# Node stage with four buffers, a fifth of the gathers moved to the edge stage, and index lists copied early, in a graph network kernel

## The chip, the cores and the metric

The kernel runs on one core of a Trainium2 chip. The metric is the device time of one execution in microseconds (us). Engines: TensorE (PE; its weight loads are PEld), VectorE (DVE), ScalarE (ACT), GpSimd (POOL) and SyncE (SP, which here only issues DMAs). POOL issues the indirect DMAs (gathers and scatters of rows by a list of indices).

## The reference

A graph with N = 50000 nodes and E = 25000 edges (sorted by their destination `dst`), 96 features per node. All is in fp32.

```python
h = relu(layernorm(x))
for l in 0, 1:                                   # attention over edges and a loop at every node
    out = gat_layer(h, src, dst, W[l], ...)      # 4 heads, softmax over the edges of a dst, mean of the heads
    h = relu(batchnorm(out)) + h
x = x + h
h = relu(layernorm(x))
m = h[src] + edge_attr
aggr = segment_sum(m, dst)
out = (1 + eps) * h + relu(aggr @ W1 + b1) @ W2 + b2
return x + out
```

## The kernel before

**Tiles and stages.** Nodes and edges go in 20 chunks (`CHUNKS`): 2500 nodes or 1250 edges each, laid out as 125 partitions (`P`) by 20 (`TILES`) or 10 (`ET`) rows of 96 floats. One gather fetches 125 rows of 384 B by one column of indices, so a chunk of edges takes 10 gathers per list. The stages run one after the other, with a barrier of all engines between them: `prepare` (lists of indices turned into columns `src_i`, `dst_i`, `tail_i` of 200 columns); `first_layer`; `edge_softmax`, `aggregate` and `batch_norm` of layer 0; `second_layer`; the same three of layer 1; `third_nodes` (the node stage); `third_edges` (the edge stage). Each engine has a program of its own per stage; all order is written out by hand with semaphores, and `over_chunks` (L54) unrolls four chunks and loops over the rest. Nothing plans the order.

**Index lists.** In each stage that gathers or scatters, POOL copies a chunk's columns of indices into `index[b]` (two buffers), waits for that copy, and issues the chunk's indirect DMAs, each with `index[b][:, j]`. Before it overwrites `index[b]` it waits until the DMAs of the chunk two back have landed. This stands in `first_layer` (L453 to L464; two lists, 20 gathers per chunk from `x` into `pairs`), `aggregate` (L822 to L832; 10 scatters per chunk, each behind a wait for ACT's `out_evac`), `second_layer` (L1112 to L1121), `third_nodes` (L1242 to L1250) and `third_edges` (L1443 to L1454; 10 scatters per chunk into the output, behind two waits for DVE's `final_ready`).

**Node stage** (`third_nodes`, L1186). Per chunk: SP loads `resT` (96 x 2500, L1223) and `xrow` (125 x 1920); PE projects `resT` (L1260); ACT applies batch norm and relu into `actT` (L1293); DVE adds it to `resT` (L1329); PE turns it back (L1271); DVE adds `xrow` (L1311) and makes the statistics (L327); ACT normalises (L359); DVE makes the result in two instructions (L1320, L1323); SP stores it. DVE works on chunk c (addition), c-1 (rows) and c-2 (result) in one turn. Beside that, POOL gathers the rows of `out_rows` at the edges' sources into `src_row` (L1249), and SP stores them to `src_rows` in DRAM (L1218), for the edge stage. All tiles have two buffers. SP's turn for chunk c is, in this order: load `resT` once chunk c-2 is turned back, load `xrow` once chunk c-2 is summed, store the gathered rows of chunk c-1 (behind a wait for their gathers, L1216), store the result of chunk c-3.

**Edge stage** (`third_edges`, L1346). SP loads per chunk the gathered source rows (`src_rows`) and the destinations' rows (`out_pairs`) into `row`, and `resT`, `xrow`, `msg` and the list of destinations. PE turns the rows (L1471), and five turns later DVE writes the result `final` (L1667), which POOL scatters into the output (L1452). `dma_rows` (L301) issues each transfer of rows as two DMAs, of 112 and 13 partitions.

## Time and profile before

| what | value |
|---|---|
| median of 3 runs | 3139.43 us (3119.61 to 3149.52) |
| the profiled execution | 3136.21 us, its span 3134.4 us |
| mean granted TensorE clock, of full speed | 0.779 |
| busy PE / DVE / ACT / POOL | 69% / 65% / 44% / 61% |
| DMA | 561.84 MB, mean 179 GB/s |

Times in the rows are us from the start of the span unless marked ns. A group of instructions is given as: line, engine, operation, output <- inputs, count, busy time in all, mean ns of one, idle time of the engine just before them and what ended it. "issue" is idle time for which the profile shows nothing that was waited for. In rows of stretches, behind the busy times of the engines, stand the granted TensorE clock, the mean busy share of the 16 DMA engines and GB/s.

### The profile page before, as it was taken

To read this page: it belongs to the slowest core of one execution; us is meant where nothing else is said; L and a number is where in the kernel's file an instruction comes from. 1 tells how busy PE (TensorE), PEld (TensorE's weight loads), DVE (VectorE), ACT (ScalarE), POOL (GpSimd) and SP (SyncE) were. 2 spreads that over 40 slices of the span, in tenths; PEclk is the share of its full clock that TensorE was granted. 3 is DMA by queue.
4 is the path that set the end of the run, shared out by engine and by line. 5 is a ranking of instruction groups with operands and counts; after the bars stand their busy time and mean duration, and the time that the engine had idled before them with its cause. 6 is when DMAs were issued, how large, how long until landed. Compare 5 with 4: busy or idle time off the path is not lost. (4 is left out here: it accounts for less than half of the span.)

```text
span 3134.4 us, 47046 instructions
## 1 busy us (share of the span) xinstructions
PE 2152.2 (69%) x11550; PEld 1667.0 (53%) x11550; DVE 2048.7 (65%) x5545; ACT 1386.0 (44%) x3843; POOL 1901.4 (61%) x1547
## 2 busy tenths in 40 slices
PE   1676666556999954887776599996545442589984
PEld 1566565554666644777765366664322221466762
DVE  6656565647999954222223799996667675599891
ACT  1222222224666611434443466662155554477671
POOL 6777777713777614766551277672388884067777
PEclk9665666667999987766676799998866665588797
DMA  4767676753444478999998344446878885999971
GB/s 107 194 176 192 177 197 172 197 160 98 132 127 139 117 190 202 275 280 283 281 276 244 85 136 135 137 126 158 193 183 201 196 194 142 220 222 219 220 164 24
DMA packets 200685, 561.84 MB, mean 179 GB/s; under 512 B 110325, under 2 KB 117718, under 8 KB 181396
## 3 DMA queue, kind: packets, MB, share of 16 engines
q1 hardware_dynamic: 108846, 496.96, 58.8%
q0 software_dynamic: 89600, 62.77, 10.0%
q10 hardware_dynamic: 2150, 1.09, 0.1%
q8 instruction: 35, 0.57, 0.1%
q14 instruction: 54, 0.44, 0.0%
HBM read 353.99 MB, written 220.80 MB: 183 GB/s over the span
## 5 line engine op out<-in xcount | busy, mean ns | idle before, releaser
L830 POOL DMA_INDIRECT out_rows<-aggr_out_row,aggr_index x400 | 505.4, 1264 | 255.4 <-issue 159.5
L463 POOL DMA_INDIRECT first_pairs<-in_x,first_index x400 | 487.1, 1218 | 134.9 <-issue 117.0
L924 ACT ACTIVATE aggr_prod<-aggr_dst_v,aggr_alpha_c 125x96 f32<-125x96 f32 x1600 | 413.4, 341 | 291.9 <-PE aggr_dst_v L957 287.9
L1452 POOL DMA_INDIRECT out<-edges_final,edges_index x200 | 277.9, 1389 | 188.4 <-issue 167.9
L954 PE MATMUL aggr_src_v<-all_w_heads,aggr_xT 125*125 125x384 f32 x800 | 337.1, 503 | 19.0 <-DMA aggr_xT<-pairT 16.6
L1249 POOL DMA_INDIRECT nodes_src_row<-out_rows,nodes_index x200 | 302.9, 1514 | 73.7 <-issue 55.3
L1120 POOL DMA_INDIRECT second_row_edge<-out_rows,second_index x200 | 284.3, 1421 | 73.7 <-issue 55.6
L957 PE MATMUL aggr_dst_v<-all_w_heads,aggr_xT 125*125 125x384 f32 x800 | 326.0, 490 | 0.0
L1260 PE MATMUL nodes_dense<-nodes_resT,all_w_bar 96*96 96x500 f32 x200 | 143.2, 889 | 198.9 <-DMA nodes_resT<-x1T 198.9
L1172 DVE TENSOR_TENSOR second_resT_node<-second_resT_node,second_actT_node 96x2500 f32<-96x2500 f32 x20 | 55.2, 2758 | 302.0 <-ACT second_actT_node L1149 302.0
L886 DVE TENSOR_TENSOR aggr_prod<-aggr_src_v,aggr_alpha_c 125x384 f32<-125x384 f32 x400 | 222.5, 556 | 45.3 <-PE aggr_src_v L954 21.7
L570 PE MATMUL first_turned<-all_eye,first_norm_node 125*96 125x125 f32 x400 | 97.0, 410 | 221.8 <-DVE first_norm_node L368 220.5
L943 PEld LDWEIGHTS aggr_sums<-aggr_part,aggr_same 125*125 125x125 f32 x800 | 142.8, 187 | 163.9 <-DVE aggr_part L866 86.7
L853 DVE TENSOR_TENSOR aggr_prod<-aggr_prod 125x384 f32<-125x384 f32 x400 | 219.9, 550 | 0.5 <-ACT aggr_prod L924 0.5
L327 DVE BATCH_NORM_STATS2 first_ln_edge_half<-first_pairs 125x6 f32<-125x96 f32 x400 | 65.8, 243 | 222.5 <-DMA first_pairs<-in_x,first_index 222.5
L957 PEld LDWEIGHTS aggr_dst_v<-all_w_heads,aggr_xT 125*125 125x125 f32 x800 | 151.4, 189 | 109.2 <-issue 2.5
L570 PEld LDWEIGHTS first_turned<-all_eye,first_norm_node 125*96 125x96 f32 x400 | 64.2, 185 | 254.4 <-issue 189.3
L1260 PEld LDWEIGHTS nodes_dense<-nodes_resT,all_w_bar 96*96 96x96 f32 x200 | 48.1, 252 | 281.3 <-issue 247.9
L943 PE MATMUL aggr_sums<-aggr_part,aggr_same 125*125 125x96 f32 x800 | 150.7, 270 | 29.6 <-DVE aggr_part L866 29.6
L1024 DVE BATCH_NORM_STATS2 norm_stats<-norm_turned 96x500 f32 (+1 forms) x200 | 121.6, 668 | 71.6 <-PE norm_turned L1008 71.3
L1008 PE MATMUL norm_turned<-all_eye,norm_row 125*96 125x125 f32 x800 | 99.5, 283 | 86.9 <-DMA norm_row<-out_rows 71.6
L946 PE MATMUL aggr_sums<-aggr_out_row,aggr_carry 125*125 125x96 f32 x800 | 153.2, 273 | 0.4
(247 smaller groups left out, 5375.3 us busy)
## 6 DMA issues: line engine op xcount, KB each, us to landing
aggr_xT<-pairT SPq DMA_DIRECT2D x40, 937.5 KB
norm_row<-out_rows SPq DMA_DIRECT2D x40, 840.0 KB
aggr_dst_row<-in_dst SPq DMA_DIRECT2D x40, 610.4 KB
h0T<-first_normT_node SPq DMA_DIRECT2D x20, 937.5 KB, 8.9
pairT<-first_normT_edge SPq DMA_DIRECT2D x20, 937.5 KB, 13.1
second_resT_node<-h0T SPq DMA_DIRECT2D x20, 937.5 KB
second_resT_edge<-pairT SPq DMA_DIRECT2D x20, 937.5 KB
x1T<-second_resT_node SPq DMA_DIRECT2D x20, 937.5 KB
```

The lines of the kernel that those rows point to most:

```text
L463: pool.indirect_dma_start(pairs[b][:, j, :], None, A["x"], bass.IndirectOffsetOnAxis(index[b][:, j:j + 1], 0)).then_inc(gathered[b], 16)
L830: pool.indirect_dma_start(K.out[l][:, :], bass.IndirectOffsetOnAxis(index[b][:, j:j + 1], 0), out_row[b][:, j, :], None, bounds_check=N - ...
L853: nc.vector.tensor_tensor(prod[q][:, 0:H, :], prod[q][:, 0:H, :], prod[q][:, H:2 * H, :], ALU.add).then_inc(halved, 1)
L886: nc.vector.tensor_tensor(prod[q][:, 0:H, :], src_v[s][0:P, 0:V].rearrange("p (h f) -> p h f", h=H), bc(alpha[b][:, 0:H, j].unsqueeze(2), ...
L924: last = nc.scalar.activation(prod[q][:, H + h, :], dst_v[s][0:P, h * D:(h + 1) * D], ACT.Copy, scale=alpha[b][:, H + h, j:j + 1])
L943: nc.tensor.matmul(sums[s][0:P, 0:D], lhsT=same[b][:, j, :], rhs=part[q][:, :], start=True, stop=False)
L954: nc.tensor.matmul(src_v[s][0:P, 0:V], lhsT=xT[b][:, j * P:(j + 1) * P], rhs=K.w[l][:, :], start=True, stop=True).then_inc(src_done, 1)
L957: nc.tensor.matmul(dst_v[s][0:P, 0:V], lhsT=xT[b][:, (ET + j) * P:(ET + j + 1) * P], rhs=K.w[l][:, :], start=True, stop=True).then_inc(dst ...
L1120: pool.indirect_dma_start(row[EDGE][b][:, j, :], None, K.out[0][:, :], bass.IndirectOffsetOnAxis(index[b][:, j:j + 1], 0)).then_inc(gather ...
L1249: pool.indirect_dma_start(src_row[b][:, j, :], None, K.out[1][:, :], bass.IndirectOffsetOnAxis(index[b][:, j:j + 1], 0)).then_inc(gathered ...
L1260: nc.tensor.matmul(dense[g % 4][0:D, 0:TG * P], lhsT=K.w_bar[1][:, :], rhs=resT[b][:, g * TG * P:(g + 1) * TG * P], start=True, stop=True) ...
L1452: pool.indirect_dma_start(K.y[:, :], bass.IndirectOffsetOnAxis(index[p][:, j:j + 1], 0), final[p][:, j, :], None, bounds_check=N - 1, oob_ ...
```

## The change

Three things. (1) `index` of the next chunk is copied while two indirect DMAs of the present chunk are still to be issued (`AHEAD = 2`), in all five places; the lists are ten columns longer, so that the copy behind the last chunk finds columns to read. (2) The node stage has four buffers (`DEEP`) of `resT`, `xrow`, `final`, `src_row` and `index`; loads wait for chunk c-4; results are stored six chunks behind the loads, and gathered rows are stored in four of five turns. (3) The source rows of the last four chunks (`LATE`) are no longer gathered in the node stage, stored and loaded again, but gathered into SBUF (`late_row`) at the start of the edge stage.

```diff
+AHEAD = 2
+LATE, DEEP = 4, 4
+EARLY = CHUNKS - LATE
...
-def over_chunks(eng, body, buffers=2):
+def over_chunks(eng, body, buffers=2, stop=CHUNKS):
     for c in range(4):
         body(c, c % buffers, c // buffers)
-    with eng.Fori(4 // buffers, CHUNKS // buffers) as i:
+    with eng.Fori(4 // buffers, stop // buffers) as i:
...
@@ prepare, VectorE @@
+            for ids in (K.src_i, K.dst_i, K.tail_i):
+                nc.vector.memset(ids[:, EDGE_TILES:EDGE_TILES + ET], 0).then_inc(made, 1)
...
@@ first_layer, GpSimd @@
+            def list_rows(c, b):
+                pool.tensor_copy(index[b][:, 0:ET], K.src_i[:, bass.ds(c * ET, ET)]).then_inc(index_ready, 1)
+                pool.tensor_copy(index[b][:, ET:TILES], K.dst_i[:, bass.ds(c * ET, ET)]).then_inc(index_ready, 1)
+
             def body(c, b, i):
                 wait(pool, ln[EDGE].normed, c * GROUPS - GROUPS)
                 wait(pool, raw_stored[b], i * 32)
-                wait(pool, gathered[b], i * (16 * TILES))
                 pool.sem_inc(pool_go, 1)
-                pool.tensor_copy(index[b][:, 0:ET], K.src_i[:, bass.ds(c * ET, ET)]).then_inc(index_ready, 1)
-                pool.tensor_copy(index[b][:, ET:TILES], K.dst_i[:, bass.ds(c * ET, ET)]).then_inc(index_ready, 1)
                 pool.wait_ge(index_ready, c * 2 + 2)
                 pool.sem_inc(pool_go, 1)
                 for j in range(TILES):
+                    if j == TILES - AHEAD:
+                        wait(pool, gathered[1 - b], (i if b else i - 1) * (16 * TILES) + 16 * TILES)
+                        pool.sem_inc(pool_go, 1)
+                        list_rows(c + 1, 1 - b)
                     pool.indirect_dma_start(pairs[b][:, j, :], None, A["x"],
...
@@ third_nodes @@
-        resT, xrow = pair("resT", [D, COLS]), pair("xrow", [P, TILES, D])
+        resT, xrow = ring("resT", [D, COLS]), ring("xrow", [P, TILES, D])
+        final = ring("final", [P, TILES, D])
-        src_row = pair("src_row", [P, ET, D])
-        index = pair("index", [P, ET], i32)
+        src_row = ring("src_row", [P, ET, D])
+        index = ring("index", [P, ET], i32)
...
             def body(c, b, i):
-                wait(sp, y_done, (c - 1) * RGROUPS)
+                wait(sp, y_done, (c - 3) * RGROUPS)
                 sp.sem_inc(sp_go, 1)
                 sp.dma_start(resT[b][:, :], K.x1T[c]).then_inc(res_in[b], 16)
-                wait(sp, y_sum, (c - 1) * RGROUPS)
+                wait(sp, y_sum, (c - 3) * RGROUPS)
                 sp.sem_inc(sp_go, 1)
                 dma_rows(sp, flat(xrow[b][:, :, :]), x_nodes[c], x_in[b])
-                if not first(c):
-                    store_src(c - 1, 1 - b, i if b else i - 1)
-                if not first(c, 2):
-                    store(c - 3, 1 - b)
...
+            src_stored = 0
+            for c in range(CHUNKS):
+                body(c, c % DEEP, c // DEEP)
+                if c >= 6:
+                    store(c - 6, (c - 6) % DEEP)
+                while src_stored < c * 4 // 5 - 3:
+                    store_src(src_stored, src_stored % DEEP, src_stored // DEEP)
+                    src_stored += 1
+            for c in range(CHUNKS - 6, CHUNKS):
+                if src_stored < EARLY:
+                    store_src(src_stored, src_stored % DEEP, src_stored // DEEP)
+                    src_stored += 1
+                store(c, c % DEEP)
...
@@ third_nodes, GpSimd @@
-            over_chunks(pool, body)
+            list_rows(0, 0)
+            over_chunks(pool, body, DEEP, stop=EARLY)
...
@@ third_edges, SyncE @@
             def load(c, p):
                 wait(sp, t_done, (c - 1) * GROUPS)
                 sp.sem_inc(sp_go, 1)
-                dma_rows(sp, flat(row[p][:, 0:ET, :]), K.src_rows[c], row_in[p])
+                if not after(c):
+                    dma_rows(sp, flat(row[p][:, 0:ET, :]), K.src_rows[c], row_in[p])
...
@@ third_edges, GpSimd @@
+            for k in range(LATE):
+                for j in range(ET):
+                    at = (EARLY + k) * ET + j
+                    pool.indirect_dma_start(late_row[k][:, j, :], None, K.out[1][:, :],
+                                            bass.IndirectOffsetOnAxis(K.src_i[:, at:at + 1], 0)).then_inc(late_in, 16)
+            list_rows(0, 0)
             all_chunks(pool, body)
...
@@ third_edges, TensorE, turn @@
+                    wait(pe, row_in[p], n * 64 + 64 if not after(c) else EARLY // 2 * 64 + ((c - EARLY) // 2 + 1) * 32)
+                    if after(c):
+                        wait(pe, late_in, (c - EARLY + 1) * (16 * ET))
...
+                    rows = late_row[c - EARLY] if after(c) and j < ET else row[p]
```

In `aggregate`, `second_layer`, `third_nodes` and `third_edges`, `list_rows` copies their one list in the same way, behind the same kind of wait. `after(c)` is true for an unrolled chunk of the last four. The last nine turns of that stage are unrolled instead of the last five. The engines of the node stage take their buffers by the chunk's number modulo four.

## Rows read from the trace of the kernel before

**Rows 1.** The page, part 2: the span in 40 slices of 78.4 us
```profile
POOL 6777777713777614766551277672388884067777
...
DMA  4767676753444478999998344446878885999971
```

**Rows 2.** Stretches: first layer, aggregation, second layer, node stage, edge stage twice
```profile
core 0: us, PE busy (x) PEld busy (x) DVE busy (x) ACT busy (x) POOL busy (x), PEclk, DMA share, GB/s
...
14.00:655.00 641.00, 387.39 (x2278) 351.61 (x2279) 399.67 (x1896) 171.16 (x329) 493.41 (x438) 0.66 0.65 178
...
745.00:1120.00 375.00, 350.33 (x1580) 230.67 (x1580) 342.91 (x887) 231.13 (x984) 259.39 (x219) 0.99 0.44 123
...
1211.00:1690.00 479.00, 354.15 (x2343) 341.14 (x2344) 108.49 (x40) 193.02 (x297) 288.93 (x219) 0.71 0.97 276
...
2282.20:2599.00 316.80, 150.87 (x480) 76.42 (x480) 220.68 (x545) 180.77 (x418) 257.17 (x179) 0.67 0.81 194
...
2659.00:2759.00 100.00, 56.55 (x286) 48.08 (x287) 61.55 (x151) 51.77 (x116) 0.19 (x1) 0.58 1.00 222
...
2759.00:2965.00 206.00, 181.91 (x1051) 140.30 (x1049) 180.20 (x433) 146.90 (x332) 152.60 (x117) 0.84 1.04 220
```

**Rows 3.** Groups by line, POOL: first layer's gathers, node stage's gathers and list copies
```profile
L463 POOL DMA_INDIRECT first_pairs<-in_x,first_index x400 | 487.1, 1218 | 134.9 <-issue 117.0 <-POOL first_index L459 17.9
...
L1249 POOL DMA_INDIRECT nodes_src_row<-out_rows,nodes_index x200 | 302.9, 1514 | 73.7 <-issue 55.3 <-POOL nodes_index L1245 17.8 <-DMA src_rows<-nodes_src_row 0.6
...
L1245 POOL COPY nodes_index<-all_src_i 125x10 int32 (+1 forms) x20 | 12.9, 645 | 95.1 <-POOLq L109 95.0
```

**Rows 4.** POOL's timeline, first layer, between two chunks (start, length, instruction, idle before)
```profile
327.57 1.21 POOL L463 DMA_INDIRECT first_pairs<-in_x,first_index  x1 [0.31 <-issue]
328.79 0.20 POOL L458 COPY first_index<-all_src_i 125x10 int32 x1
328.92 0.19 POOL L459 COPY first_index<-all_dst_i 125x10 int32 x1
330.06 1.22 POOL L463 DMA_INDIRECT first_pairs<-in_x,first_index  x1 [0.94 <-POOL first_index L459]
```

**Rows 5.** Waits of SP's queue, node stage (total us, times, longest)
```profile
SPq L1217 <- DMA nodes_src_row<-out_rows,nodes_index: 225.1, 20, 20.0
```

**Rows 6.** Timeline of all engines, one chunk of the node stage
```profile
2399.58 2.76 DVE L1329 TENSOR_TENSOR nodes_resT<-nodes_resT,nodes_actT 96x2500 f32<-96x2500 f32 x1 [6.73 <-ACT nodes_actT L1293]
...
2400.71 2.72 POOL L1249 DMA_INDIRECT nodes_src_row<-out_rows,nodes_index  x1 [0.30 <-issue]
...
2402.26 2.34 DVE L1311 TENSOR_TENSOR nodes_ysum<-nodes_yp,nodes_xrow 125x480 f32<-125x480 f32 x4
...
2403.73 1.21 POOL L1249 DMA_INDIRECT nodes_src_row<-out_rows,nodes_index  x1 [0.30 <-issue]
...
2413.42 0.18 DVE L351 SCALAR_TENSOR_TENSOR nodes_ln_shift<-nodes_ln_msum,nodes_ln_factor 125x20 f32<-125x20 f32 x1
```

**Rows 7.** Instructions on the tile nodes_resT: the 20 additions (min/median/max ns, first and last start)
```profile
L1329 DVE TENSOR_TENSOR nodes_resT<-nodes_resT,nodes_actT x20: 2757/2759/2760, 2253.8 to 2615.1; 96x2500 f32<-96x2500 f32 x20
```

**Rows 8.** Timeline of SP's queue: last store of nodes, first load of edges
```profile
2653.08 0.32 SPq L303 DMA_DIRECT2D out<-nodes_final  x1
...
2659.08 0.33 SPq L303 DMA_DIRECT2D edges_row<-src_rows  x1
```

**Rows 9.** The page, part 3: queues
```profile
q1 hardware_dynamic: 108846, 496.96, 58.8%
...
q0 software_dynamic: 89600, 62.77, 10.0%
```

**Rows 10.** POOL's timeline, edge stage: first scatters of chunks 0, 10 and 12
```profile
2759.78 1.22 POOL L1452 DMA_INDIRECT out<-edges_final,edges_index  x1 [100.47 <-issue]
...
2955.31 1.20 POOL L1452 DMA_INDIRECT out<-edges_final,edges_index  x1 [4.80 <-DVE edges_final L1667]
...
2992.80 1.20 POOL L1452 DMA_INDIRECT out<-edges_final,edges_index  x1 [1.08 <-issue]
```

More of the change, by code:

```diff
@@ L51, in wait, with after @@
     eng.wait_ge(sem, count)
-def over_chunks(eng, body, buffers=2):
+def over_chunks(eng, body, buffers=2, stop=CHUNKS):
     for c in range(4):
         body(c, c % buffers, c // buffers)
-    with eng.Fori(4 // buffers, CHUNKS // buffers) as i:
+    with eng.Fori(4 // buffers, stop // buffers) as i:
         for b in range(buffers):
             body(i * buffers + b, b, i)
+def after(c):
+    return isinstance(c, int) and c >= EARLY
 def earlier(c, b, j, k):
@@ L285, in _ @@
             go.step(nc.vector.tensor_tensor(gap[:, :], gap[:, :], tail_c[:, :], ALU.mult))
-            go.step(nc.vector.tensor_scalar(K.tail_i[:, :], gap[:, :], float(N), None, ALU.add))
+            go.step(nc.vector.tensor_scalar(K.tail_i[:, 0:EDGE_TILES], gap[:, :], float(N), None, ALU.add))
         @block.tensor
@@ L1111, in _, with list_rows @@
         def _(pool):
+            def list_rows(c, b):
+                pool.tensor_copy(index[b][:, :], K.src_i[:, bass.ds(c * ET, ET)]).then_inc(index_ready, 1)
             def body(c, b, i):
-                wait(pool, gathered[b], i * (16 * ET))
                 wait(pool, t_done, bank_no(c - 2, EDGE, GROUPS))
                 pool.sem_inc(pool_go, 1)
-                pool.tensor_copy(index[b][:, :], K.src_i[:, bass.ds(c * ET, ET)]).then_inc(index_ready, 1)
                 pool.wait_ge(index_ready, c + 1)
@@ L1119, in body @@
                 for j in range(ET):
+                    if j == ET - AHEAD:
+                        wait(pool, gathered[1 - b], (i if b else i - 1) * (16 * ET) + 16 * ET)
+                        pool.sem_inc(pool_go, 1)
+                        list_rows(c + 1, 1 - b)
                     pool.indirect_dma_start(row[EDGE][b][:, j, :], None, K.out[0][:, :],
                                             bass.IndirectOffsetOnAxis(index[b][:, j:j + 1], 0)).then_inc(gathered[b], 16)
+            list_rows(0, 0)
             over_chunks(pool, body)
@@ L1248, in body @@
                 for j in range(ET):
+                    if j == ET - AHEAD:
+                        n = (b + 1) % DEEP
+                        wait(pool, gathered[n], (i if n else i + 1) * (16 * ET))
+                        pool.sem_inc(pool_go, 1)
+                        list_rows(c + 1, n)
                     pool.indirect_dma_start(src_row[b][:, j, :], None, K.out[1][:, :],
                                             bass.IndirectOffsetOnAxis(index[b][:, j:j + 1], 0)).then_inc(gathered[b], 16)
-            over_chunks(pool, body)
+            list_rows(0, 0)
+            over_chunks(pool, body, DEEP, stop=EARLY)
         @block.tensor
@@ L1366, in third_edges @@
         final = pair("final", [P, ET, D])
+        late_row = [sb(f"late_row{k}", [P, ET, D]) for k in range(LATE)]
         index = pair("index", [P, ET], i32)
@@ L1392, in all_chunks @@
                 body(c, c % BUFFERS, c // BUFFERS)
-            with eng.Fori(2, CHUNKS // BUFFERS) as i:
+            with eng.Fori(2, EARLY // BUFFERS) as i:
                 for b in range(BUFFERS):
                     body(i * BUFFERS + b, b, i)
-            for c in range(CHUNKS, CHUNKS + DEPTH):
+            for c in range(EARLY, CHUNKS + DEPTH):
                 body(c, c % BUFFERS, c // BUFFERS)
@@ L1442, in _, with list_rows, scatter @@
         def _(pool):
-            def scatter(c, p, n):
-                wait(pool, scattered[p], n * (16 * ET))
+            def list_rows(c, p):
+                pool.tensor_copy(index[p][:, :], K.tail_i[:, bass.ds(c * ET, ET)]).then_inc(index_ready, 1)
+            def scatter(c, p, n, before):
+                pool.wait_ge(index_ready, c + 1)
                 pool.sem_inc(pool_go, 1)
-                pool.tensor_copy(index[p][:, :], K.tail_i[:, bass.ds(c * ET, ET)]).then_inc(index_ready, 1)
-                pool.wait_ge(index_ready, c + 1)
                 for j in range(ET):
+                    if j == ET - AHEAD:
+                        wait(pool, scattered[1 - p], before * (16 * ET))
+                        pool.sem_inc(pool_go, 1)
+                        list_rows(c + 1, 1 - p)
                     if j % RG == 0:
@@ L1457, in body @@
                 if on(c, 5):
-                    scatter(c - 5, 1 - b % 2, turns(b, i, 5))
+                    scatter(c - 5, 1 - b % 2, turns(b, i, 5), turns(b, i, 6) + 1)
+            for k in range(LATE):
[3 more added lines that the diff above has]
+                                            bass.IndirectOffsetOnAxis(K.src_i[:, at:at + 1], 0)).then_inc(late_in, 16)
+            list_rows(0, 0)
             all_chunks(pool, body)
@@ L1467, in turn @@
                 if g == 0:
-                    wait(pe, row_in[p], n * 64 + 64)
+                    wait(pe, row_in[p], n * 64 + 64 if not after(c) else EARLY // 2 * 64 + ((c - EARLY) // 2 + 1) * 32)
+                    if after(c):
+                        wait(pe, late_in, (c - EARLY + 1) * (16 * ET))
                 wait(pe, t_evac, c * GROUPS + max(g - 1, 0))
                 for k in range(TG):
-                    last = nc.tensor.transpose(turned[g % 2][0:D, k * P:(k + 1) * P], row[p][:, g * TG + k, :], K.eye[:, :])
+                    j = g * TG + k
+                    rows = late_row[c - EARLY] if after(c) and j < ET else row[p]
+                    last = nc.tensor.transpose(turned[g % 2][0:D, k * P:(k + 1) * P], rows[:, j, :], K.eye[:, :])
                 last.then_inc(t_done, 1)
```

71 lines of the change are left out of this document (38 added, 33 removed).

## The prediction

> **What bounds the kernel now.** I read the page's slices first, then cut the span at the stages and read stretches, then groups by line, waits and timelines. POOL is busy six to eight tenths of most of the span [rows 1], but that average hides stages with different limits, so each stage is read by itself [rows 2].
>
> First layer (641 us): POOL. Its 400 gathers take 487.1 us and the idle time before them 134.9 us [rows 3]; with the copies of the lists (0.20 + 0.13 us per chunk, [rows 4]) that is 629 of the 641 us. The DMA engines stand at 0.65.
>
> Aggregation: TensorE, busy 350 of 375 us; the DMA share is 0.44. The second stretch of this kind is alike. Second layer: the DMA engines, share 0.97. [rows 2]
>
> Node stage: POOL again, though the slices don't tell it at once. Its 200 gathers, the idle time before them and the copies make 302.9 + 73.7 + 12.9 = 389.5 us [rows 3], about as long as the stage's 20 additions last from first to last plus one period (2253.8 to 2615.1, 19.02 us each, [rows 7]). SP's queue waits 225.1 us for the gathers [rows 5], and the loads stand behind that wait. DVE needs 14.0 us per chunk (2399.58 to 2413.60, [rows 6]), ACT 180.77/16 = 11.3, TensorE 9.4; the DMA share is 0.81 [rows 2]. So three engines idle for a quarter of the stage or more.
>
> Edge stage: for its first 100 us the DMA engines (share 1.00, POOL idle), then the DMA engines (1.04) and the chain of producers together, to about 2965 [rows 2]; from there POOL's scatters. POOL last waits for a result of DVE at 2955.31 (4.80 us), and afterwards goes from scatter to scatter [rows 10].
>
> A gather takes 1.21 us and 0.30 us of idle time, 1.51 from start to start [rows 4, 6]. In the node stage its mean is 1.514 instead of 1.21: one that starts inside the addition of L1329 (2400.71, the addition ends at 2402.34) lasts to 2403.43, 1.09 us past that end, while the one at 2403.73 runs beside L1311, which reads PSUM, in 1.21 us [rows 6]. These stalls are 302.9 - 200 x 1.21 = 60.9 us for gathers and 12.9 - 20 x 0.20 = 8.9 us for copies, 70 us over 20 chunks of DVE's work.
>
> **The change part by part.** *Early lists, first layer.* Between two chunks the gap is 2.49 us (327.57 to 330.06) instead of 1.51: two copies (0.33) and a gap of 0.94 instead of 0.30 [rows 4]. The copies stay on POOL, two gathers earlier; what goes is the wait for them, 0.64 us at most. A new wait (the other buffer's gathers, issued 18 gathers before) finds its count reached; the gathers queued behind it feed DVE. No row shows a copy followed by a gather that does not wait for it. Bounds: nothing is saved, and a second wait costs as much again (+12 us), or all 0.64 is (-12). I take 0.60 x 19 = **-11.4 us**, nearer the gap of 0.30, which every gather without a wait has.
>
> *Early lists, aggregations and second layer.* POOL's boundary lies beside TensorE (350 of 375 us) and the DMA engines (0.97) [rows 2]. I take **0**; from the same 0.64, each stage has -13 to +13 us if that cover is gone.
>
> *Node stage: 16 chunks of gathers.* POOL's own need becomes 160 x 1.51 = 242, 16 x 0.25 for the copies = 4, and the stalls. These go with DVE's instructions, of which none is removed, so I keep all 70: 316 us, from 2241 to 2557, 19.7 per gathered chunk. Were they to shrink with the gathers, it would be 302.
> The Trainium skill (GPSIMD Engine Reference, section Specifications) says that GpSimd's way to SBUF is shared with VectorE, and that instructions with two SBUF inputs collide with it. That speaks against counting a fifth of the stalls as gained; by it the 316 stand, without it 302, and the sum below is the same, as POOL ends early in both.
>
> *Node stage: four buffers.* A load of chunk c waits for chunk c-4 instead of c-2, so it leads by three periods, and SP no longer waits for the gathers of chunk c-1 before the next load. The new store of gathered chunk k stands at chunk (k+4) x 5/4 in SP's order; k = 8 is issued at about 2254 + 12.5 x 15 = 2441, and gather 8 is done at 2241 + 9 x 19.7 = 2418, so SP (behind it: the next loads, a result's store) does not stall; POOL wants that buffer at 2477, 36 us after the store's issue. What is late next? DVE and ACT: 14.0 us plus DVE's start after ACT, 14.3. The DMA engines: 0.81 x 316.8/16 = 16.0 us per chunk; a fifth of the gather and of the store goes. By the queues' shares a gathered MB costs 0.100 x 3134.4/62.77 = 5.0 us and another 0.588 x 3134.4/496.96 = 3.7 [rows 9], so 0.2 x 0.48 x 8.7 = 0.8, leaving 15.2, or 15.7 at a share of 0.97. I take the middle of 14.3 and 15.7: **a period of 15.0**. The additions then end 19 x (19.02 - 15.0) = **-76.4 us** earlier. The end of the stage is 44.0 us behind the last addition (2659.08 - 2615.1, [rows 7, 8]); the chain of DVE and ACT that fills it stays, and POOL's last store (2557) lies ahead of it. Stage end about 2583. Bounds: 14.0 (-95) to POOL's 389.5 kept (0), below as a rival.
>
> *Late gathers in the edge stage.* 40 gathers, 40 x 1.51 = 60 us, and perhaps 10 of stalls, ahead of the first scatter, which comes 100.47 us after POOL's start there [rows 10]; that idle time covers them on POOL. If they took more than 100 us, each us more delays all scatters. They are not covered on the DMA engines: the share is 1.00 [rows 2], and 4 x 0.48 MB at 5.0 us per MB is **+9.6 us**. The loads that they replace fall on the last four chunks, past 2965, where POOL sets the pace, so they give nothing back. Bounds: 0, to +19 at twice the price.
> The Trainium skill (DMA: Bandwidth & Descriptors, section Issuing engines are not separate DMA queues) says that transfers share the same 16 engines whichever engine issues them. By that the idle POOL hides nothing of it: +9.6; without the rule it would be 0, and the whole sum 10 us lower.
>
> *Early lists, edge stage.* Behind 2955 POOL is the bound for nine boundaries (1.08 instead of 0.30 idle, [rows 10]): 9 x 0.65 = **-5.9 us**; ahead of it producers set the pace.
>
> *Rest.* Three memsets at the start lie beside the wait for the lists' loads, and more semaphores are cleared: 0, at most 1 us each. Longer straight code in SP and at the edge stage's end: 0.
>
> Sum: -11.4 - 76.4 + 9.6 - 5.9 = -84.1. The profiled execution has 3136.2 us (span 3134.4): 3052.1. The median of the runs is 3.2 above it, so I forecast **3055**.
>
> **The rivals.** (a) *The DMA engines set the node stage.* The stretch moves 194 GB/s x 19.8 us = 3.84 MB per chunk, 3.65 after the change. At the 222 GB/s of the saturated edge stage [rows 2] that is 16.4 us: -49.8 instead of -76.4, 3082. For it: deep loads, gathers and stores at once. Against: the second layer reached 276 GB/s at 0.97. Chance 0.18.
>
> (b) *The early copy saves nothing*: the gap of 0.94 belongs to any gather behind a copy, not to the wait. Then 0 and +9.6 in place of -11.4 and +3.7: 3073. For it: no row shows the pair without a wait. Against: the copy itself starts at the gather's end without a gap [rows 4]. Chance 0.12.
>
> (c) *POOL stays the bound of the node stage, and the kernel becomes slower.* Per gather, all included, it takes 389.5/200 = 1.95 us now and 1.97 by my sum. DVE packed into 15 us leaves fewer gaps; if it stalls each gather more, at 389.5/160 = 2.43 us nothing is left of the 76 us (3132, within 1%); slower by over 1% it is from about 389.5 + 39 = 429 us, 2.68 us per gather. At 3.0, every gather stalled once by about an instruction of DVE, POOL needs 480: 3139 + 90 - 8 = 3221. For it: single gathers of 2.72 [rows 6]. Against: the stalls are counted by DVE's instructions, and their number stays. Chances: 0.05 within 1%, 0.04 slower.
>
> **How the numbers follow.** The forecast has 0.61: its own range is 3030 (period 14.0, first layer -12, edges 0) to 3070. Over 1% faster (about 31 us, what a measurement of this kernel can tell from no change) are it, (a) and (b): 0.91; within 1% 0.05, slower 0.04. The range goes from 3025, a little below the forecast's own, to 3095, so that it holds (a) and (b), short of both at once (3082 + 18 = 3100); it leaves out (c) and part of the tails.
>
> **What would show it.** Right: L1329's 20 additions 15 us apart; a DMA share of 0.95 or more and POOL's gathers done about 26 us before the node stage ends; SP's wait for the gathers near nothing; 1.9 us between the chunks' gathers in the first layer instead of 2.49, and a stage some 11 us shorter; first scatter about 110 us after the edge stage's first load instead of 101; gaps of 0.30 before scatters. Wrong: additions 16.4 us apart with a full DMA share (a); an idle gap of 0.94 behind the early copies (b); gathers of 2.4 us and SP waiting for them (c); or a gain in the second layer or the aggregations, which I count at nothing.

## The result, and the profile after

The changed kernel takes 3055.56 us (median of 4 runs, 3050.89 to 3066.7) against 3131.2 us for the kernel before, measured beside it (4 runs, 3119.61 to 3149.52): a ratio of 0.976 with a 95% interval of 0.9728 to 0.9792. The forecast was 3055 us, in a range of 3025 to 3095. The total came out as forecast; several of its terms did not, and they cancelled. The base helped too: the forecast took 84.1 us off a median of 3139 us from three runs, and by the medians here the gain is 75.6 us off 3131.2. The profiled execution took 3055.09 us, its span is 3053.3 us.

Cut at the stages' first transfers, gathers or memsets, the two profiled executions compare like this (us):

| stretch | before | after | difference | forecast |
|---|---|---|---|---|
| start to the last gather of the first layer | 640.3 | 628.0 | -12.3 | -11.4 |
| on to the second layer's first load (softmax, aggregation, norm of layer 0) | 569.8 | 572.2 | +2.4 | 0 |
| second layer and its softmax | 547.5 | 555.6 | +8.1 | 0 |
| aggregation and norm of layer 1 | 482.4 | 482.7 | +0.3 | 0 |
| node stage | 419.1 | 337.9 | -81.2 | -76.4 |
| edge stage | 475.3 | 476.9 | +1.6 | +3.7 |
| span | 3134.4 | 3053.3 | -81.1 | -84.1 |

So the gain is the node stage's and, for about a seventh, the first layer's. In the page's slices of the changed kernel (part 2, as [rows 1]; a slice is now 76.3 us) the node stage lies in slices 30 to 34: POOL stands at 8 in three of them, in four before, and the DMA row at 9 in two, where it had 7 and 8:

```profile
POOL 6888888812766632756564056666058886557787
...
DMA  4677767763444458999999444444889975999971
```

The same view as [rows 2], two stretches of the node stage and the edge stage's first 100 us after:

```profile
core 0: us, PE busy (x) PEld busy (x) DVE busy (x) ACT busy (x) POOL busy (x), PEclk, DMA share, GB/s
2300.00:2400.00 100.00, 83.12 (x212) 46.80 (x213) 97.98 (x239) 78.61 (x186) 85.91 (x54) 0.60 1.03 256
2400.00:2500.00 100.00, 82.63 (x217) 46.59 (x216) 97.69 (x240) 78.07 (x185) 86.21 (x53) 0.62 0.92 258
2576.40:2676.40 100.00, 43.68 (x195) 37.70 (x196) 49.80 (x130) 39.84 (x88) 54.89 (x41) 0.53 1.03 212
```

In the node stage DVE is busy for 98 of 100 us: it is the bound now, with POOL at 86 close behind. The DMA engines move 256 to 258 GB/s there, where they moved 194 before. The tile nodes_resT (as [rows 7]) gives the period, (2514.8 - 2253.6)/19 = 13.75 us:

```profile
L1374 DVE TENSOR_TENSOR nodes_resT<-nodes_resT,nodes_actT x20: 2746/2758/2760, 2253.6 to 2514.8; 96x2500 f32<-96x2500 f32 x20
```

Groups of POOL's instructions by line (as [rows 3]):

```profile
L478 POOL DMA_INDIRECT first_pairs<-in_x,first_index x400 | 487.1, 1218 | 120.2 <-issue 115.0 <-POOL first_index L465 3.4 <-DVE first_norm_edge L378 1.8
...
L1293 POOL DMA_INDIRECT nodes_src_row<-out_rows,nodes_index x160 | 261.6, 1635 | 47.6 <-issue 44.4 <-POOL nodes_index L1280 2.6 <-DMA src_rows<-nodes_src_row 0.6
...
L1280 POOL COPY nodes_index<-all_src_i 125x10 int32 (+1 forms) x17 | 12.2, 717 | 94.5 <-POOLq L117 94.4
```

A fifth of the node stage's gathers is gone, but their busy time fell only from 302.9 to 261.6 us: the mean of one rose from 1.514 to 1.635 us. POOL is ready with them at about 2560, 320 us after the stage's start.

The list of SP's waits in the node stage (as [rows 5]; total us, times, longest) shows a queue that waits less for gathers, and first of all for TensorE, which turns chunk c-4 back:

```profile
SPq L1254 <- PE nodes_yp L1316: 136.2, 16, 20.8
...
SPq L1249 <- DMA nodes_src_row<-out_rows,nodes_index: 83.7, 7, 17.5
```

The last load of `resT` is issued at 2474.9. The same list for the time behind it (2475.6 to 2577):

```profile
SPq L1249 <- DMA nodes_src_row<-out_rows,nodes_index: 74.3, 5, 17.5
```

So only 9.4 of the 83.7 us stand ahead of a load; in the rest SP has nothing but stores left and waits for POOL's last chunks.

POOL's timeline at a boundary between two chunks of the first layer (as [rows 4]), at the node stage's last gather, and in the edge stage behind a list copy:

```profile
319.82 1.21 POOL L478 DMA_INDIRECT first_pairs<-in_x,first_index  x1 [0.30 <-issue]
321.03 0.20 POOL L464 COPY first_index<-all_src_i 125x10 int32 x1
321.17 0.19 POOL L465 COPY first_index<-all_dst_i 125x10 int32 x1
321.54 1.22 POOL L478 DMA_INDIRECT first_pairs<-in_x,first_index  x1 [0.18 <-POOL first_index L465]
...
2558.81 1.21 POOL L1293 DMA_INDIRECT nodes_src_row<-out_rows,nodes_index  x1 [0.30 <-issue]
...
2914.79 0.36 POOL L1492 COPY edges_index<-all_tail_i 125x10 int32<-125x10 int32 x1
2915.34 1.21 POOL L1505 DMA_INDIRECT out<-edges_final,edges_index  x1 [0.19 <-POOL edges_index L1492]
```

A gather starts 0.18 us behind an early copy; it was 0.94 with the wait between, and it is 0.30 behind another gather. The step around the two copies is 321.54 - 319.82 = 1.72 us.

SP's timeline from the node stage's last store of gathered rows to the edge stage's first load (as [rows 8]):

```profile
2561.90 0.32 SPq L313 DMA_DIRECT2D src_rows<-nodes_src_row  x1
...
2562.77 0.77 SPq L313 DMA_DIRECT2D out<-nodes_final  x1
...
2569.72 0.85 SPq L314 DMA_DIRECT2D out<-nodes_final  x1
...
2576.40 0.32 SPq L313 DMA_DIRECT2D edges_row<-src_rows  x1
```

The last addition starts at 2514.8, and the stage ends 61.6 us later, not 44.0 as before: SP waits for POOL's last gather, stores the gathered rows, and only behind that the last three results. DVE's last instruction on a result, in DVE's timeline:

```profile
2550.63 2.16 DVE L1368 TENSOR_TENSOR nodes_final<-nodes_final,all_mlp_empty 125x1920 f32<-125x1920 f32 x1
```

The last result is thus ready at 2552.8, 9.1 us ahead of that last store of gathered rows (2561.9); the two before it are ready at 2528.4 and 2540.6.

In the edge stage the first scatter comes 2689.3 - 2576.4 = 112.9 us after the first load (before: 100.7), the scatters then last 358.3 us from first start to last start (before: 369.0).

### The profile page after: what moved, and what is told of

Its sections match the earlier page's. It is cut to its first block and busy times, and to the rows that moved or that the text cites. A ratio compares the mean times of both kernels' runs of the same rounds, so it can differ in the third digit from the quotient of the medians.

```text
span 3053.3 us, 46562 instructions
## 1 busy us (share of the span) xinstructions
PE 2216.2 (73%) x11550; PEld 1729.9 (57%) x11550; DVE 2049.2 (67%) x5548; ACT 1383.0 (45%) x3843; POOL 1916.0 (63%) x1550
## 5 line engine op out<-in xcount | busy, mean ns | idle before, releaser
L1293 POOL DMA_INDIRECT nodes_src_row<-out_rows,nodes_index x160 | 261.6, 1635 | 47.6 <-issue 44.4
L1305 PE MATMUL nodes_dense<-nodes_resT,all_w_bar 96*96 96x500 f32 x200 | 150.8, 912 | 64.7 <-ACT nodes_actT L1338 47.9
L369 ACT ACTIVATE nodes_norm<-nodes_ysum,nodes_ln_shift,nodes_ln_factor 125x96 f32<-125x96 f32 x400 | 145.4, 453 | 26.7 <-DVE nodes_ln_shift L361 26.7
```

Of the source, the lines that this page charges most:

```text
L1293: pool.indirect_dma_start(src_row[b][:, j, :], None, K.out[1][:, :], bass.IndirectOffsetOnAxis(index[b][:, j:j + 1], 0)).then_inc(gathered ...
```

## The experiments

All diffs are against the changed kernel. Differences of a few us between single traces are read with care: the second layer alone, with the same code, varies by 13 us over ten traces (below). The node stage is steadier: its changed code takes 337.0 to 337.9 us in five traces.

**1. Early lists alone.** No late gathers, two buffers in the node stage, and SP's old order.

```diff
-LATE, DEEP = 4, 4
+LATE, DEEP = 0, 2
...
-                wait(sp, y_done, (c - 3) * RGROUPS)
+                wait(sp, y_done, (c - 1) * RGROUPS)
...
-                while src_stored < c * 4 // 5 - 3:
-                    store_src(src_stored, src_stored % DEEP, src_stored // DEEP)
-                    src_stored += 1
+                if 1 <= c <= EARLY:
+                    store_src(c - 1, (c - 1) % DEEP, (c - 1) // DEEP)
...
```

> The changed kernel with the node stage's two buffers and old order of SP, and no late gathers: the early lists alone. Theory: they are worth what POOL's boundaries are worth where POOL sets the pace: first layer -12 us, node stage 20 x 0.6 = -12, edge stage -6 to -11, nothing in the aggregations: about 3100 us, a node stage of about 407 us from its first load to the edge stage's (419.1 before, 337.9 changed). Rival: the second layer loses 8 us through the early lists (1200 to 1756 against 1210 to 1758): about 3108, with that stage near 556 us instead of 547.

Measured: 3113.19 us (10 runs, 3087.98 to 3122.7), ratio 0.9935 [0.9905, 0.9964]; span of the profile 3099.5. Additions, gathers and scatters by tile, with their first and last start:

```profile
L1371 DVE TENSOR_TENSOR nodes_resT<-nodes_resT,nodes_actT x20: 2757/2759/2790, 2253.1 to 2598.2; 96x2500 f32<-96x2500 f32 x20
...
L1290 POOL DMA_INDIRECT nodes_src_row<-out_rows,nodes_index x200: 1205/1209/3696, 2239.2 to 2607.0; - x100
...
L1502 POOL DMA_INDIRECT out<-edges_final,edges_index x200: 1185/1194/3918, 2737.6 to 3093.9; - x100
```

and the first 100 us of its edge stage (columns as in [rows 2]):

```profile
2642.50:2742.50 100.00, 62.20 (x308) 50.50 (x309) 67.15 (x174) 56.06 (x123) 4.16 (x5) 0.60 0.99 240
```

The node stage lasts 404.5 us, the edge stage 457.0, 18 less than before and 20 less than after. The first scatter comes 95.1 us after the first load (2642.5). So the edge stage's +1.6 is a sum of two larger terms: about -18 by the early lists and about +18 to +20 by the late gathers. The node stage is near the theory's 407 us; the second layer lasted 554.8 us here, as the rival had it, and experiments 2, 9 and 12 take that up.

**2. The second layer's lists as before.** The copy stands again at the head of the chunk, with its wait; all else is the changed kernel.

```diff
-                    if j == ET - AHEAD:
-                        wait(pool, gathered[1 - b], (i if b else i - 1) * (16 * ET) + 16 * ET)
-                        pool.sem_inc(pool_go, 1)
-                        list_rows(c + 1, 1 - b)
...
```

> The changed kernel with the lists of the second layer copied as before. Theory: the 8 us that the second layer became longer are the early lists' doing (gathers that start earlier beside a full DMA share): 3047, the stage at 547 us from its first load to the next aggregation's first memset. Rival: they are what such a DMA-bound stage varies by from one execution to the next: 3055, and the stage anywhere from 545 to 557, as in the other kernels of this set that keep the early lists there.

Measured: 3046.27 us (6 runs, 3040.89 to 3057.04), 0.9733 [0.9702, 0.9765]. In its profile the second layer and its softmax last 565.7 us, not less but 10 more than with early lists. The time is what the theory gave, but its stage is not: that speaks against the early lists as the source of the +8.1. One trace doesn't settle it; experiments 9 and 12 take it up.

**3. Four buffers alone.** No late gathers; the node stage's buffers and SP's new order are kept.

```diff
-LATE, DEEP = 4, 4
+LATE, DEEP = 0, 4
...
-                while src_stored < c * 4 // 5 - 3:
+                while src_stored < c - 3:
```

> The changed kernel with nothing late: all 20 chunks gathered in the node stage, with four buffers, gathered rows stored in every turn. Theory: POOL sets the node stage, 200 x 1.51 + 20 x 0.4 + 70 us of stalls = 380 us, so it stays near 400 us from its first load to the edge stage's, and the edge stage gets back the 12 us at its start: about 3105. Rival: SP's wait for the gathers ahead of the loads was the bound, and four buffers alone lift it: a node stage of 338 us or less, 3043.

Measured: 3096.47 us (4 runs, 3081.63 to 3109.22), 0.9896 [0.9847, 0.9945]. Additions, gathers and the edge stage's loads by tile:

```profile
L1374 DVE TENSOR_TENSOR nodes_resT<-nodes_resT,nodes_actT x20: 2748/2758/2760, 2246.0 to 2543.4; 96x2500 f32<-96x2500 f32 x20
...
L1293 POOL DMA_INDIRECT nodes_src_row<-out_rows,nodes_index x200: 1205/1212/3695, 2232.6 to 2612.1; - x100
...
L313 SPq DMA_DIRECT2D edges_row<-src_rows x20: 312/318/389, 2630.1 to 2969.4; - x20
```

With four buffers DVE runs ahead, one addition per 15.65 us, but POOL still needs 380 us, and the stage ends behind it: 398.7 us, 5.8 less than in experiment 1 and near the theory's 400.

**4. Late gathers alone.** Two buffers and SP's old order, as in experiment 1, but only 16 chunks gathered in the node stage.

```diff
-LATE, DEEP = 4, 4
+LATE, DEEP = 4, 2
```

> The changed kernel with two buffers and the old order of SP in the node stage, the last four chunks still gathered in the edge stage. Theory: POOL's need falls to about 316 us, but SP still waits for each chunk's gathers before the loads behind them, so 16 turns go at POOL's 19.0 us and only the last four at about 15: a node stage of about 403 us, 3120. Rival: POOL's need alone decides: a node stage of about 336 us, 3053.

Measured: 3114.98 us (10 runs, 3096.55 to 3150.66), 0.994 [0.9907, 0.9973]. Additions and gathers by tile:

```profile
L1371 DVE TENSOR_TENSOR nodes_resT<-nodes_resT,nodes_actT x20: 2758/2759/2760, 2249.5 to 2587.9; 96x2500 f32<-96x2500 f32 x20
...
L1290 POOL DMA_INDIRECT nodes_src_row<-out_rows,nodes_index x160: 1205/1209/3736, 2236.9 to 2530.6; - x160
```

and SP's waits in its node stage:

```profile
SPq L1249 <- DMA nodes_src_row<-out_rows,nodes_index: 170.6, 16, 19.4
```

POOL is done at 2532, and yet the additions go on to 2587.9, 17.81 us apart in the mean (18.4 for the sixteen chunks that POOL gathers): as long as SP's loads stand behind the wait for the gathers of chunk c-1, POOL's pace per chunk is the loads' pace, however few chunks it has. The stage lasts 396.2 us, 8.3 less than in experiment 1. Together the two parts give 404.5 - 337.9 = 66.6 us, nearly five times the sum of what each gives alone (14.1). The node stage had two bounds one behind the other: POOL's total, and SP's order behind POOL. That the second is the order and not the number of buffers is argued, since this experiment takes both back at once: SP waits 170.6 us for gathers here and 37.0 for TensorE to turn back a chunk.

**5. Late gathers in another place.** The 40 gathers move from the edge stage's start into the norm of layer 1, where POOL is idle; their tiles live in an outer stage.

```diff
+        @block.gpsimd
+        def _(pool):
+            if l == 1:
+                for k in range(LATE):
+                    for j in range(ET):
+                        at = (EARLY + k) * ET + j
+                        pool.indirect_dma_start(K.late_row[k][:, j, :], None, K.out[1][:, :],
+                                                bass.IndirectOffsetOnAxis(K.src_i[:, at:at + 1], 0)).then_inc(K.late_in, 16)
...
```

> The changed kernel with the 40 late gathers issued in the batch norm of layer 1, where POOL is idle, instead of at the start of the edge stage. Theory: the first scatter of the edge stage came 12 us later (112.9 us after the stage's first load, 100.7 before) because the late gathers take DMA time from the first loads: here it comes at 101 again, the edge stage is about 10 us shorter, and the batch norm (95 us, DMA share 0.82 to 0.92) takes 0 to 10 us more: 3045 to 3057. Rival: the delay has another cause (the unrolled turns, the lists): it stays at 112, and the batch norm's cost comes on top: 3055 to 3065.

Measured: 3042.46 us (6 runs, 3035.71 to 3049.86), 0.9693 [0.9657, 0.9728]. Its norm stage and the edge stage's first 100 us (columns as in [rows 2]):

```profile
2145.00:2253.00 108.00, 63.37 (x400) 56.76 (x400) 67.19 (x106) 1.50 (x2) 48.48 (x41) 0.75 0.91 196
...
2590.00:2690.00 100.00, 62.48 (x308) 50.76 (x309) 67.17 (x174) 56.13 (x123) 4.07 (x5) 0.60 1.00 237
```

and its scatters by tile:

```profile
L1513 POOL DMA_INDIRECT out<-edges_final,edges_index x200: 1185/1189/3922, 2685.2 to 3039.1; - x100
```

The same norm stage of the changed kernel, for comparison:

```profile
2148.50:2238.50 90.00, 48.64 (x400) 43.91 (x400) 64.47 (x106) 1.51 (x2) 0.06 (x1) 0.92 0.87 214
```

The first scatter comes 95.2 us after the first load, as in experiment 1: the late gathers had cost 112.9 - 95.2 = 17.7 us there. But the norm stage grew by the same, from 90.0 to 107.9 us (87.8 to 93.9 in the twelve traces without gathers there), where the theory had 0 to 10 us; POOL, idle in both places, hid none of it: the cost is on the DMA engines. The rate shows it: 237 GB/s without the gathers and 212 with them at the edge stage's start, 214 and 196 in the norm. TensorE's granted clock is lower in this norm in the mean (0.75 of full speed against 0.92), but TensorE and DVE are busy for 63 and 67 of its 108 us, so neither sets its length. The edge stage, 455.2 us, is also within 2 us of that of experiment 1, which loads four chunks more: the loads left out give nothing back.

The Trainium skill (DMA: Bandwidth & Descriptors, section Issuing engines are not separate DMA queues) says that transfers interleave on the same 16 engines whichever engine started them. These two traces agree, with 17.7 and 17.9 us.

**6. One DVE instruction less per chunk.** The addition of mlp_empty (L1368) to the result is left out; 20 instructions go, each with both inputs in SBUF, 2.16 us long.

```diff
-                wait(dve, final_half, c + 1)
-                nc.vector.tensor_tensor(final[b][:, :, :], final[b][:, :, :],
-                                        bc(K.mlp_empty[:, :].unsqueeze(1), [P, TILES, D]), ALU.add).then_inc(final_ready, 1)
```

> The changed kernel without DVE's second instruction per chunk of the node stage: the addition of the constant row mlp_empty to the result is left out (20 instructions of 2.16 us). Theory: gathers stall behind DVE's instructions with two inputs in SBUF, about 1.4 us for each of these, and POOL's last gather sets the end of the node stage: POOL ends 20 to 28 us earlier and so does the stage, near 3030. Rival 1: the stalls are the DMA queues': POOL's gathers keep their mean of 1.635 us, 3055. Rival 2: DVE sets the end of the stage: it moves by 19 x 2.2 = 41 us, 3014.

Measured in a single run: 3024.7 us. The group of gathers, then additions by tile:

```profile
L1293 POOL DMA_INDIRECT nodes_src_row<-out_rows,nodes_index x160 | 239.2, 1495 | 50.7 <-issue 48.0 <-POOL nodes_index L1280 2.4 <-DMA src_rows<-nodes_src_row 0.3
...
L1371 DVE TENSOR_TENSOR nodes_resT<-nodes_resT,nodes_actT x20: 2757/2758/2760, 2244.1 to 2488.0; 96x2500 f32<-96x2500 f32 x20
```

The gathers' busy time falls by 261.6 - 239.2 = 22.4 us, 1.1 us for each instruction removed; the gathers themselves, their number and their bytes are as before. POOL ends 22.2 us earlier and the stage (315.7 us) is 22.2 us shorter, as the theory had it. One of the instructions in the changed kernel's timelines, with the gather that starts inside it:

```profile
2400.10 2.16 DVE L1368 TENSOR_TENSOR nodes_final<-nodes_final,all_mlp_empty 125x1920 f32<-125x1920 f32 x1
...
2401.45 1.89 POOL L1293 DMA_INDIRECT nodes_src_row<-out_rows,nodes_index  x1 [0.31 <-issue]
```

The gather ends 1.08 us behind the instruction's end, instead of 1.21 us behind its own start. So POOL's stalls go with DVE's instructions, and POOL's end sets the stage's end. The additions come 12.84 us apart, 0.9 less and not 2.16: with DVE busy for 89% of the time (2290 to 2488) something else limits them too; what does was not tested. The Trainium skill (GPSIMD Engine Reference, section Specifications) says that GpSimd's SBUF interface is shared with VectorE and that instructions with two SBUF inputs contend for it; these 22 us agree.

**7. Six late chunks, gathered in the norm.** As experiment 5, with 6 chunks late and 14 gathered in the node stage (`LATE, DEEP = 6, 4`, SP's order `c * 7 // 10 - 3`, POOL's loop unrolled).

> As the kernel with the late gathers in the batch norm, with six chunks late instead of four. Theory: in the changed kernel POOL's last gathers (2560) hold up the end of the node stage, 61.6 us after the last addition instead of 44.0; with 14 chunks POOL is done at about 2520, and the stage ends 17 us earlier; the batch norm gets 20 gathers more (up to 5 us): about 3035. Rival: the end is set by something else, and six late chunks only cost: 3050 to 3065.

Measured: 3048.19 us (6 runs, 3022.76 to 3062.45), 0.9707 [0.9662, 0.9752]. The node stage is 319.9 us, the norm 123.0: 33 us more than without gathers there, for 60 of them. What the node stage gains by two chunks less (17.2 us against experiment 5) the norm pays nearly in full (15.1), where the theory had up to 5. But these 15 us are not the price of the other experiments. POOL's timeline in the norm has a long gap before its 40th gather, and its last one:

```profile
2237.42 1.21 POOL L1024 DMA_INDIRECT late_row<-out_rows,all_src_i  x1 [28.36 <-issue]
...
2267.68 1.21 POOL L1024 DMA_INDIRECT late_row<-out_rows,all_src_i  x1 [0.30 <-issue]
```

The norm ends at 2272.5, 3.6 us behind POOL. Its last load is issued at 2234.2, and in experiment 5, where POOL is done long before, the end comes 22 us behind the last load (2230.8, 2252.9). So here POOL sets the norm's end, by an estimate from these times some 16 us late.

**8. Six late chunks in the edge stage.**

```diff
-LATE, DEEP = 4, 4
+LATE, DEEP = 6, 4
...
-                while src_stored < c * 4 // 5 - 3:
+                while src_stored < c * 7 // 10 - 3:
...
```

> The changed kernel with six late chunks, all gathered at the start of the edge stage. Theory: the node stage ends 17 us earlier, as above; 60 late gathers take POOL about 119 us and the DMA engines 5 us more, so the first scatter comes 10 to 15 us later than with four: 3045 to 3055. Rival: POOL's extra gathers are covered there, and the whole 17 us stay: 3038.

Measured: 3035.59 us (6 runs, 3024.63 to 3041.39), 0.9669 [0.9633, 0.9705]. Additions, gathers and the edge stage's loads by tile:

```profile
L1375 DVE TENSOR_TENSOR nodes_resT<-nodes_resT,nodes_actT x20: 2747/2758/2760, 2254.1 to 2512.8; 96x2500 f32<-96x2500 f32 x20
...
L1293 POOL DMA_INDIRECT nodes_src_row<-out_rows,nodes_index x140: 1206/1213/3440, 2240.0 to 2527.8; - x140
...
L313 SPq DMA_DIRECT2D edges_row<-src_rows x14: 303/394/1302, 2557.0 to 2810.1; - x14
```

POOL is done 28 us ahead of the stage's end, and the tail behind the last addition is 2557.0 - 2512.8 = 44.2 us again, as before the change. So the 17.6 us by which the changed kernel's tail is longer come with POOL's late end. The stage is 318.2 us long. The total is the rival's and not the theory's: the first scatter comes 117.7 us after the first load, only 5 later than with four late chunks.

**9 to 12. Repeats, side by side on one chip.** Kernel 8 with the second layer's lists as in experiment 2; kernel 8 again; the changed kernel again; experiment 2 again.

> Six late chunks in the edge stage, and the second layer's lists copied as before. Theory: the early lists of the second layer do nothing for or against the time, and the 8 us were what that stage varies by: equal to the kernel with six late chunks in the same call within 0.3%, about 3036. Rival: they cost some 8 us there: 3028.

> Six late chunks once more, beside the changed kernel on one chip. Theory: 18 us less than the changed kernel (3036 to 3054), the node stage near 319 us. Rival: the difference of the two calls was that of the chips: within 8 us of each other.

> The changed kernel once more, as the measure for the others of this call: about 3055, the node stage near 338 us, the second layer anywhere from 546 to 566.

> The changed kernel with the second layer's lists as before, beside the changed kernel on one chip. Theory (the stage's own variation): within 0.3% of the changed kernel. Rival (the early lists cost 8 us): 3047 against 3055.

Measured, beside the kernel before at 3129.0 us (11 runs):

| kernel | us (runs) | ratio | second layer and softmax | node stage | edge stage |
|---|---|---|---|---|---|
| 9, six late, second layer as before | 3034.69 (5) | 0.9692 [0.9668, 0.9716] | 554.0 | 319.9 | 481.2 |
| 10, six late | 3045.42 (6) | 0.9707 [0.9672, 0.9743] | 554.7 | 320.2 | 483.0 |
| 11, the changed kernel | 3052.04 (6) | 0.9731 [0.9705, 0.9757] | 559.0 | 337.1 | 474.9 |
| 12, second layer as before | 3048.28 (6) | 0.9737 [0.9701, 0.9773] | 552.4 | 337.0 | 475.8 |

The second layer: with early lists ten traces lie between 546.1 and 559.0 us, mean 553.8; with the old lists four (the kernel before among them) between 547.5 and 565.7, mean 554.9. So no trace shows that the early lists change anything there, and the +8.1 of the first comparison lies within what that stage varies by. The medians of the whole time are lower with the old lists in all three pairs (experiment 2 by 9.3 us, 9 by 10.7, just over the 0.3% of its theory, 12 by 3.8), but the intervals of each pair overlap: a cost of a few us is not shown and not excluded.

Six late chunks: the node stage is 17 to 20 us shorter than the changed kernel's in every trace, the edge stage takes 477 to 483 us, against 466 to 477 in the six traces with four late chunks there. The first measurement has it at a ratio of 0.9669, with an interval below that of the changed kernel's 0.976; side by side it is 6.6 us ahead, nearer the rival's 8 than the theory's 18, and the intervals overlap. It is faster than the kernel before beyond doubt, and ahead of the changed kernel by the medians of both measurements; how far stays open.

## Why the prediction was right, and which of its terms were not

**First layer, -11.4: right** (-12.3 to the last gather). The step came out at 1.72 us instead of 1.89, as a copy without a wait costs even less than I took. Rival (b), that the gap of 0.94 belongs to the copy, falls.

**Aggregations and second layer, 0: right** within what the traces can tell: for the second layer by the fourteen traces above, though the first pair of profiles alone read +8.1; the stretch with layer 0's aggregation lasts 572.9 us in the mean of thirteen traces, against 569.8 in the one before.

**POOL's need in the node stage, 316 us: right in its reason** (320). I kept all 70 us of stalls for four fifths of the gathers. After the change they are 261.6 - 160 x 1.21 = 68.0 for gathers and 8.8 for copies, 77 in all; experiment 6 shows that removing DVE's instructions removes part of them. Rival (c) falls: a gather takes 2.01 us with all included (261.6 + 47.6 + 12.2 over 160), short of the 2.43 at which nothing would have been left.

**The period, 15.0: mis-sized, 13.75 measured.** I took the middle of DVE's 14.3 and the DMA engines' 15.7, and both were too high. DVE's turn of 14.0 us in [rows 6] is packed closer, below the forecast's lower bound. The 15.7 came from the share: 194 GB/s at 0.81 read as a capacity of 240. The same engines then carried 256 to 258 GB/s, at shares of 1.03 and 0.92. Rival (a) fell on the same ground: 222 GB/s of the edge stage's mixture is no ceiling for the node stage's. The period is DVE's, at 98 of 100 us, and 19 x (15.0 - 13.75) = 24 us better than forecast.

**The tail, 44.0: wrong, 61.6 measured.** The failed step is "POOL's last store (2557) lies ahead of it". It was true of a stage that ends at 2583; with the shorter period the chain of DVE and ACT would have ended at about 2559, and POOL's 2560 became the end, with a store and the last three results behind it. Of the 17.6 us some 9 are the time from the last result (2552.8) to POOL's last store (2561.9); the rest is the issue of three results that SP's order holds back behind that store, two of them ready since 2528.4 and 2540.6. Whether another order of SP's stores gives that part back, no run tests. The two errors are one: POOL's 320 us leave no room for a faster period, so the stage's -81.2 lies near the -76.4 although neither of its two numbers does. Experiment 8 bears it out: with POOL's need cut, the tail is 44.2.

**SP's wait for gathers, "near nothing": wrong as a total**, 83.7 us, **and nearly right for the loads**, 9.4. Those come because I placed the store of chunk k by a period of 15; at 13.75 SP comes to it earlier, while POOL is no faster. With three periods of lead the loads bear it: DVE stays at 98 of 100 us. The other 74.3 us I left out: by the forecast's own numbers too, SP is through with its loads at about 2494 (the last addition at 2539 less three periods) and POOL with its gathers only at 2557. That wait is the tail seen from SP.

**Late gathers, +9.6: mis-sized, about +18** (17.7 at the edge stage's start, 17.9 in the norm). The place and the reason held, busy DMA engines (shares of 1.00 and 0.87 without the gathers) while POOL is idle; the price did not. Over all traces the edge stage with four late chunks lasts 465.8 to 476.9 us (six, mean 473.7), and without gathers at its start 452.2 to 459.8 (four, mean 456.1): 17.6 us. I took the average time of a gathered MB, 5.0 us; 17.7/1.92 = 9.2 us per MB were paid, since the whole stream slows beside them, from 237 to 212 GB/s. The bound of +19, at twice the price, came nearest.

**Early lists in the edge stage, -5.9: mis-sized, about -18** (475.3 to 457.0 in experiment 1). From first to last start the scatters take 346.7 to 360.8 us, mean 355.0, over the thirteen traces with early lists, against 369.0 before: -14. I counted nine boundaries at 0.65. POOL's groups over this stretch, kernel before:

```profile
L1452 POOL DMA_INDIRECT out<-edges_final,edges_index x200 | 277.9, 1389 | 188.4 <-issue 167.9 <-DVE edges_final L1667 20.2 <-DMA out<-edges_final,edges_index 0.3
L1446 POOL COPY edges_index<-all_tail_i 125x10 int32 (+1 forms) x19 | 4.3, 227 | 0.1
```

and after:

```profile
L1505 POOL DMA_INDIRECT out<-edges_final,edges_index x200 | 278.0, 1390 | 106.0 <-issue 86.4 <-DVE edges_final L1730 15.1 <-POOL edges_index L1492 3.5
L1492 POOL COPY edges_index<-all_tail_i 125x10 int32<-125x10 int32 (+1 forms) x20 | 8.1, 403 | 0.1
```

Without the wait for the first scatter (100.5 before; 32.6 after, as the late gathers end that long ahead of it) the idle time falls from 87.9 to 73.4 us, 14.5 less, while the copies grow by 3.8: 10.7 net, which is 369.0 - 358.3. The count of boundaries was too low: in the timeline of the kernel before, 12 of the 19 have a gap of 1.02 to 1.33 us that no wait for DVE fills, nine behind 2955 and three ahead of it. The first of these:

```profile
2777.99 1.20 POOL L1452 DMA_INDIRECT out<-edges_final,edges_index  x1 [1.02 <-issue]
```

After the change all have 0.18 or 0.19: 12 x (1.07 - 0.19) = 10.6 us. The other part of the -18 is the first scatter, 93.3 to 95.2 us after the first load in the kernels with early lists and without late gathers there (experiments 1, 3, 5 and 7), 100.7 before. That stretch moves 222 GB/s before and 237 to 240 in experiments 1 and 5; why is open, and of the kernel before there is one trace.

So +9.6 - 5.9 and +18 - 18 came to nearly the same, and 15.0 with 44.0 to nearly the same as 13.75 with 61.6. The first is luck; the second is less so, since POOL's 316 us stood in the forecast as the next bound behind the period.

## What to carry to other kernels

A stage can have two bounds in series, an engine's total and a queue's order that waits for that engine: lifting one gave 6 or 8 us here, lifting both 67, so a part that gives nothing alone may be half of the gain. When a stage becomes faster than forecast, compare every other engine's total with the new end, since the tail belongs to whoever is last. Price transfers that are put beside a full stream by what the stream loses, not by their own average time, and count POOL's stalls by DVE's instructions, not by POOL's. Read a queue's waits with their times: here 74 of 84 us stood behind the last load and cost the loads nothing.

## What was unexpected of the hardware

- A DMA issued behind a copy on POOL, with no wait for that copy, starts after 0.18 to 0.19 us, earlier than behind another DMA (0.30); with the wait it took 0.94.
- The DMA engines' busy share is no linear measure of what they can carry: 194 GB/s at 0.81 before, 258 GB/s at 0.92 after, in the same stage with a fifth fewer gathers.
- Gathers of rows beside full loads lower the total rate, from 237 to 212 GB/s; 1.92 MB of them cost some 18 us in either of two places.
- One DVE instruction of 2.16 us with both inputs in SBUF costs POOL's gathers 1.1 us, by the 22.4 us for 20 of them.
- POOL stands idle before its 40th late gather, for 12.7 to 20.2 us at the edge stage's start and for 28 to 30 us in the norm, and the profile shows nothing that it waits for. Why is open.
